# The second half's transposed probabilities: one 1024-column copy and split in place of two of 512

### What is the reference?

```python
def _L0_ffn_ref(x, base_W, gate_W, lora_A, lora_B):
    xf = x.reshape(B * S, D_in)
    base = xf @ base_W.T
    top_vals, top_idx = jax.lax.top_k(xf @ gate_W.T, TOP_K)
    ...
    h = jnp.einsum('nd,erd->ner', xf, lora_A) * (gate_full * SCALING)[:, :, None]
    return (base + jnp.einsum('ner,eor->no', h, lora_B)).reshape(B, S, -1)

def _L0_attn_ref(...):
    q = hidden_states @ _dequant(q_codes, q_scales)
    ...
    scores = jnp.einsum('bhqd,bhkd->bhqk', q, k) * scale + mask[None, None]
    attn = jax.nn.softmax(scores, axis=-1)
    out = jnp.einsum('bhqk,bhkd->bhqd', attn, v)
    out = out.transpose(0, 2, 1, 3).reshape(b, s, NH * HD)
    return out @ _dequant(o_codes, o_scales)

x = x + 0.5 * _L0_ffn_ref(_layernorm(x), ...)
x = x + _L0_attn_ref(_layernorm(x), ...)
x = x + 0.5 * _L0_ffn_ref(_layernorm(x), ...)
```

### What does the change do?

The copy (`p_hi`) and the split (`p_lo`) of half 1 act on banks 1 and 2 together, as one operation of 128 x 1024 each. The semaphores `pt_done`, `pth_done` and `ptl_done` have two members in place of three: TensorE increments `pt_done[1]` once, after all eight transposes of half 1. On ScalarE the call of `p_hi(i, 2)` that stood behind `first_chunk(c)` is gone, and its columns are part of `p_hi(i, 1)`, ahead of `first_chunk(c)`.

```diff
--- before.py
+++ after.py
@@ -236,9 +236,9 @@
         exp_done = [sem("exp0_done"), sem("exp1_done")]
         rinv_done = [sem("rinv0_done"), sem("rinv1_done")]
         norm_done = [sem("norm0_done"), sem("norm1_done")]
-        pt_done = [sem(f"pt{k}_done") for k in range(3)]
-        pth_done = [sem(f"pth{k}_done") for k in range(3)]
-        ptl_done = [sem(f"ptl{k}_done") for k in range(3)]
+        pt_done = [sem("pt0_done"), sem("pt1_done")]
+        pth_done = [sem("pth0_done"), sem("pth1_done")]
+        ptl_done = [sem("ptl0_done"), sem("ptl1_done")]
         o_done = [sem("o0_done"), sem("o1_done")]
         oh_done = [sem("oh0_done"), sem("oh1_done")]
         ol_done = [sem("ol0_done"), sem("ol1_done")]
@@ -501,7 +501,6 @@
                     pe.wait_ge(ptl_done[0], i)
                 else:
                     pe.wait_ge(ptl_done[1], i)
-                    pe.wait_ge(ptl_done[2], i)
                 w = P * (t + 1)
                 for h in range(REP):
                     at = W * t + h * w
@@ -520,7 +519,7 @@
                         at = W + h * S + kc * P
                         to = W * (1 + kc) + h * P
                         mm = pe.transpose(s_ps[:, to:to + P], probs[:, at:at + P], ident[:, :])
-                    mm.then_inc(pt_done[1 + kc], 1)
+                mm.then_inc(pt_done[1], 1)
 
             def values(i, t):
                 j, s = divmod(i, 2)
@@ -531,7 +530,8 @@
                     handed(pe, 2 * PAIRS - 2 + t)
                 for kc in range(t + 1):
                     k = 0 if t == 0 else 1 + kc
-                    pe.wait_ge(ptl_done[k], i + 1)
+                    if kc == 0:
+                        pe.wait_ge(ptl_done[t], i + 1)
                     mm = split_product(y_ps[t], (v_hi[:, HALVES * s + kc, :], v_lo[:, HALVES * s + kc, :]),
                                        (pT_hi[:, k, :], pT_lo[:, k, :]), kc == 0, kc == t)
                 mm.then_inc(o_done[t], 1)
@@ -692,9 +692,9 @@
                 if heads[-1] == REP - 1:
                     mm.then_inc(norm_done[t], 1)
 
-            def p_hi(i, k):
-                act.wait_ge(pt_done[k], i + 1)
-                split_hi(pT_hi[:, k, :], s_ps[:, k * W:(k + 1) * W], pth_done[k])
+            def p_hi(i, t):
+                act.wait_ge(pt_done[t], i + 1)
+                split_hi(pT_hi[:, t:2 * t + 1, :].rearrange("p k n -> p (k n)"), s_ps[:, t * W:(2 * t + 1) * W], pth_done[t])
 
             def item(i):
                 a, b, c = units_of(i)
@@ -727,7 +727,6 @@
                 p_hi(i, 1)
                 if c is not None:
                     first_chunk(c)
-                p_hi(i, 2)
                 if last:
                     act.wait_ge(nmr_done, ROOTS1 + 1)
                     norm(0, xh[1], 0, xh_done)
@@ -957,9 +956,10 @@
                 dve.wait_ge(exp_done[t], i + 1)
                 dve.reciprocal(rinv[:, t, :], rsum[:, t, :]).then_inc(rinv_done[t], 1)
 
-            def p_lo(i, k):
-                dve.wait_ge(pth_done[k], i + 1)
-                split_lo(pT_lo[:, k, :], s_ps[:, k * W:(k + 1) * W], pT_hi[:, k, :], ptl_done[k])
+            def p_lo(i, t):
+                dve.wait_ge(pth_done[t], i + 1)
+                lo, hi = (pT[:, t:2 * t + 1, :].rearrange("p k n -> p (k n)") for pT in (pT_lo, pT_hi))
+                split_lo(lo, s_ps[:, t * W:(2 * t + 1) * W], hi, ptl_done[t])
 
             def out_lo(i, t):
                 dve.wait_ge(oh_done[t], i + 1)
@@ -1002,8 +1002,8 @@
                         pass
                 if b is not None:
                     chunks(b)
-                for k in range(3):
-                    p_lo(i, k)
+                for t in range(HALVES):
+                    p_lo(i, t)
                 out_lo(i, 0)
                 if c is not None:
                     chunks(c)
```

### Where does the old version spend its time?

How to read it: one execution, slowest core, us unless ns; L and a number is a source line. 1 busy time by engine, 2 the same in 40 slices (tenths; PEclk the granted TensorE clock), 3 DMA queues, 4 the chain that set the end, 5 groups by cost and what they waited for, 6 DMA issues and landing times.

```text
span 1418.3 us, 20529 instructions
## 1 busy us (share of the span) xinstructions
PE 1362.8 (96%) x6784; PEld 1101.6 (78%) x6784; DVE 1135.0 (80%) x2038; ACT 876.3 (62%) x2336; POOL 663.4 (47%) x524
## 2 busy tenths in 40 slices
PE   6987799999999999999999999999999999998998
PEld 5776577787778778787878777778887888877887
DVE  6677788888888888888888888888888888886664
ACT  5644466666666666666676666666766666666451
POOL 0004266555655565546555655565556555660000
PEclk9999999999999999999999999999999999999999
DMA  6001122222222222222222222222222222220011
GB/s 229 15 31 45 37 52 66 74 58 52 67 75 61 53 68 75 60 53 67 75 60 53 67 75 60 52 64 75 58 51 68 75 60 52 68 52 1 31 45 46
DMA packets 49577, 85.99 MB, mean 61 GB/s; under 512 B 7616, under 2 KB 8512, under 8 KB 49472
## 3 DMA queue, kind: packets, MB, share of 16 engines
q1 hardware_dynamic: 49472, 84.68, 22.0%
HBM read 38.52 MB, written 4.19 MB: 30 GB/s over the span
## 4 chain that ended last, share of the span: by engine, by line
PE 87%; DVE 8%; ACT 3%; issue 1%; DMA 0%; SPq 0%; DVEq 0%; ACTq 0%
PE ps L382 15%; PE ps L384 14%; PE ps L383 14%; PE ps L482 12%; PE ps L508 12%; PE ps L483 11%; PE ps L522 4%; DVE qT L927 2%; PE ps L515 2%; ACT qT L674 2%; PE ps L491 1%; DVE bn L779 1%; PE ps L388 1%; PE ps L437 1%; DVE x L887 1%
## 5 line engine op out<-in xcount | busy, mean ns | idle before, releaser
L482 PE MATMUL ps<-xT_hi,codes 128*128 128x512 f32 x768 | 329.0, 428 | 11.0 <-DVE vT L927 3.1
L927 DVE SCALAR_TENSOR_TENSOR qT<-ps,qks,qT 128x512 f32<-128x512 f32 x384 | 287.6, 749 | 56.1 <-ACT qT L674 28.5
L483 PE MATMUL ps<-xT_lo,codes 128*128 128x512 f32 x768 | 303.3, 395 | 0.0
L681 ACT ACTIVATE probs<-ps,nmax 128x128 f32<-128x128 f32 (+1 forms) x512 | 207.9, 422 | 113.0 <-DVE nmax L954 113.0
L1066 POOL TENSOR_TENSOR qT<-qT,cosq 128x512 f32<-128x512 f32 x128 | 165.6, 1294 | 233.6 <-DMA swap<-qT 233.4
L382 PE MATMUL ps<-w_hi,oT_hi 128*128 128x512 f32 (+1 forms) x544 | 228.8, 421 | 2.5 <-DVE oT_lo L813 2.5
L482 PEld LDWEIGHTS ps<-xT_hi,codes 128*128 128x128 f32 x768 | 144.7, 188 | 95.8 <-ACT qT L674 35.6
L597 ACT ACTIVATE oT_hi<-ps 128x512 fp32r<-128x512 f32 (+1 forms) x144 | 86.0, 597 | 209.9 <-PE ps L384 172.7
L384 PE MATMUL ps<-w_lo,oT_hi 128*128 128x512 f32 (+1 forms) x544 | 212.8, 391 | 0.0
L383 PE MATMUL ps<-w_hi,oT_lo 128*128 128x512 f32 (+1 forms) x544 | 212.4, 390 | 0.0
L1066 POOL TENSOR_TENSOR kT<-kT,cosk 128x512 f32<-128x512 f32 x32 | 41.4, 1295 | 354.6 <-DMA swap<-kT 354.6
(11 more groups left out here) (97 smaller groups left out, 2438.6 us busy)
## 6 DMA issues: line engine op xcount, KB each, us to landing
swap<-qT SPq DMA_DIRECT2D x256, 128.0 KB, 2.3
raw<-qkv_codes SPq DMA_DIRECT2D x48, 256.0 KB, 2.9
raw<-o_codes SPq DMA_DIRECT2D x32, 256.0 KB, 2.9
scl<-o_scales SPq DMA_DIRECT2D x32, 256.0 KB, 3.3
swap<-kT SPq DMA_DIRECT2D x64, 128.0 KB, 2.3
out<-x SPq DMA_DIRECT2D x8, 512.0 KB, 2.8
x<-x_in SPq DMA_DIRECT2D x1, 2560.0 KB, 13.2
qT<-f_weights SPq DMA_DIRECT2D x8, 256.0 KB, 6.2
```

The source lines that it names most:

```text
L482: pe.matmul(to, codes[:, u, c, :], xT_hi[:, duo, c, :], start=True, stop=False, skip_group_check=True)
L483: pe.matmul(to, codes[:, u, c, :], xT_lo[:, duo, c, :], start=False, stop=True, skip_group_check=True).then_inc(p_done, 1)
L681: mm = act.activation(probs[:, at:at + w], s_ps[:, at:at + w], ACT.Exp, bias=nmax[:, t, h:h + 1], accum_out=rsum[:, t, h:h + 1])
L927: dve.scalar_tensor_tensor(out=to, in0=bank_of((n, c)), scalar=scale_of(n, c), in1=to, op0=ALU.mult, op1=ALU.add).then_inc(ev_done, 1)
```

### How fast was the old version?

| | |
|---|---|
| median of 3 runs | 1419.49 us (1418.47 to 1419.97) |
| profiled execution, its own time | 1420.14 us |
| profiled execution, span of the trace | 1418.3 us |
| TensorE matmul (PE) busy | 1362.8 us, 96% |
| TensorE weight load (PEld) busy | 1101.6 us, 78% |
| VectorE (DVE) busy | 1135.0 us, 80% |
| ScalarE (ACT) busy | 876.3 us, 62% |
| GpSimd (POOL) busy | 663.4 us, 47% |
| chain that ended last | PE 87%, DVE 8%, ACT 3%, issue 1% |
| mean granted TensorE clock | 0.992 of full speed |

### What was predicted before the run?

The prediction took TensorE to bound the attention. To 1419.5 us it added 61 items x 0.47 us = 28.7 us, rounded down a little for partial absorption: 1447 us, range 1437 to 1453 us.

### Faster or slower?

New time over old: 1.0203, so slower.

| | before | after |
|---|---|---|
| median | 1419.72 us (1418.47 to 1419.97, 4 runs) | 1448.24 us (1447.66 to 1448.84, 4 runs) |
| profiled execution, own time | 1420.14 us | 1447.66 us |
| span of its trace | 1418.3 us | 1445.9 us |
| TensorE matmul busy | 1362.8 us | 1372.2 us |
| VectorE busy | 1135.0 us | 1130.9 us |

The changed kernel is slower by 28.5 us, a ratio of 1.0203 with a 95% interval of 1.0185 to 1.022. VectorE and ScalarE have less work, by 4.1 and 3.3 us, and the kernel is slower all the same. The change takes a line out of TensorE's program and one out of ScalarE's, so lines shift by one: L514 and L521 are the transposes (L515 and L522 before), L507 the scores (L508 before), L812 is the split (L813 before).

The account below looks back on a forecast made before the run.

Parts of the forecast that it names:

- ScalarE's `first_chunk(c)` is on TensorE's path: At the projection unit's fourth chunk, TensorE already waits 0.29 us for ScalarE, so any delay there passes on one for one.
- It is delayed by 0.47 us: `first_chunk(c)` on ScalarE starts at about 705.89 in place of 705.42; over 61 items 28.7 us.
- The overlap of two operations on ScalarE is 0.09 us: Of the 1024-column copy's up to 1.026 us on ScalarE, 0.09 overlaps with the next operation.
- Nothing takes the delay up: Values, scores, row maxima and the next item's exponentials shift with TensorE; no slack absorbs the delay, little comes back.
- The way to the other side: Later waits of the item, set by VectorE's backlog, absorb the delay: about 1419 us; chance of within 0.2% 0.04.
- VectorE's wide split is harmless: VectorE's split of half 1 ends near 707.25, as before, and saves VectorE about 0.1 us an item.

### Why was the prediction right?

The change made the kernel slower by 28.5 us (1448.24 against 1419.72 us, ratio 1.0203, 1.0185 to 1.022); the forecast was 1447 us, and its sum without the rounding 28.7 us. The main cause of the loss: ScalarE starts `first_chunk(c)`, which empties the bank that TensorE needs for the fourth chunk of the projection unit behind the transposes, 0.45 us later in each of 61 items, and TensorE stands that much longer. About three quarters of the loss come from the one semaphore, which makes the copy of half 1 wait for all eight transposes. TensorE's wait there grew from 0.29 to 0.73 us, and in total from 35.6 to 63.2 us, which is 27.6 us for a span that grew by 27.6 us.

- **ScalarE's `first_chunk(c)` is on TensorE's path.** Shown. With nothing changed but its place, ahead of the wide copy again, TensorE's wait went back to 0.29 us and the kernel to 1432.4 us. It did not go back to 1419: the wide copy, now later, hands the split on later, and that has a price of its own.
- **It is delayed by 0.47 us.** The trace shows 0.45, so the term was 0.02 us too large. Two things make it up. With both copies ahead of it but a semaphore each, the delay was 0.11 us and the cost 7.2 us: one more copy takes 0.48 us of ScalarE, but it fills 0.25 us in which ScalarE had stood idle, and with no idle time between them each operation starts 0.1 us before the one ahead ends. With the single semaphore in addition the delay was 0.51 us and the cost 33.5 us: the copy can't begin before the eighth transpose, so ScalarE idles 0.27 us, and the overlap of about 0.1 us with the copy ahead of it is lost. (The two kernels differ in the wide split too, but it ended 1.41 us before TensorE loaded the next weights that need it.) Doing the copy in one operation then gives 0.06 us back (1.79 us in place of 1.85). So of the loss about a quarter is the place in the order (7.2 of 28.5 us), and the rest is the wait for all eight transposes. This division holds for adding the semaphore last; with the semaphore kept and only the place undone, 15.9 us came back and not 7.2.
- **The overlap of two operations on ScalarE is 0.09 us.** The wide copy ran 717.73 to 718.76 and the next operation began at 718.65, so 0.11, and 0.13 behind the second of two 512-column copies. These 0.02 us are what the delay was sized too large by. The Trainium skill, ScalarE: Activation LUTs, What ACT_TABLE_LOAD costs, has about 93 ns for it; the traces are 0.02 to 0.04 us above that. The same overlap was left out when the run that moved only the second 512-column copy was estimated; that gave 15 us for a measured 7.2.
- **Nothing takes the delay up.** Right in the sum: 27.6 us of added wait came out as 27.6 us of span. About 1.2 us had been allowed for absorption on a sum of 28.7, down to 1447; the measured 1448.24 needs none. The way to the other side, that later waits in the item would shrink because VectorE's backlog set them, did not happen: TensorE's waits for VectorE ahead of the transposes of `vT` went from 19.4 to 19.8 us and ahead of the output projection stayed at 3.1, and the waits for ScalarE's `kT` and `vT` in other units stayed at 14.2 and 9.5 us.
- **VectorE's wide split is harmless.** Right in its place in the changed kernel, where it ends 1.39 us before TensorE wants it (720.02, 721.41). With the wide split alone in the kernel before, where it had 0.28 us to spare, the time was 1420.75 us against 1418.51 (ratio 1.0015, 1.0002 to 1.0028), so at most 4 us.

What remains open is the part of the loss that is left when `first_chunk(c)` is put back ahead of the wide copy (13.9 us at the median). In its trace the split ends 0.11 us before TensorE goes on with the products of half 1, and TensorE goes on 0.20 us later than in the changed kernel, counted from the start of the scores; over 61 items that is some 12 us, and the stretch from the first to the last of these products was 12.0 us longer than before. So this wait is the likely cause, but no run took it away.

The Trainium skill, Perfetto Trace Analysis, Optimizing Scalar/DVE Operations, says that grouping into larger operations can help where the engine is saturated, and that where ScalarE or VectorE is not but causes bubbles on other engines, breaking operations up may complete work sooner. The times agree in direction: ScalarE was 62% busy, merging two copies into one saved it 3.3 us of work, and the kernel lost 28.5 us. But the size of the operation was not what cost: with two copies of 512 columns behind the same single semaphore the kernel took 1452.01 us. What cost was their common start behind the last transpose, and their place.

### What carries over to other kernels?

Before two operations are merged, look at what stands behind them on the same in-order engine: the merged operation starts with the last of its inputs, and everything behind it starts later by that wait and by the part of the work that used to stand further down. Price it at the instruction behind that the bottleneck engine waits for, from the start of one operation to the start of the next with their overlap, and multiply by the items. Here fewer instructions on an engine that was idle over a third of the time (ScalarE, 62% busy) bought nothing.

### What did the runs show of the hardware?

One copy of 1024 columns from two PSUM banks took 1.03 us (1.033 at most), two of 512 started back to back took 1.09 us together, both by ScalarE; the wide form saves 0.06 us. Two such operations in a row on ScalarE overlapped by 0.10 to 0.13 us. VectorE's split took 1.23 us for 1024 columns and 0.68 for 512. The idle gap of 0.73 us in each item on TensorE left the mean granted clock at 0.992, as before.
